# A routed network's first product, for two tiles at once instead of one

## The chip, the cores and the metric

The kernel runs on one core of one Trainium2 chip. The core has five engines that run their own instruction streams and meet at semaphores: TensorE (PE in the profile; its weight loads have a row of their own, PEld), VectorE (DVE), ScalarE (ACT), GpSimd (POOL) and SyncE (SP). Matrix products go into PSUM, which has eight banks of 512 numbers of 4 bytes per partition, 128 partitions. The metric is the device time of one execution in microseconds (us); lower is better.

## The reference, cut to what matters

Four layers run on 6250 rows of 256 numbers: a mixture of graph convolutions, an attention over slices, a graph attention, and a routed network. The change is in the last one alone:

```python
def _L1_ffn_ref(x, W1, b1, Wg, bg, Wd, bd):      # C = 256, HID = 1024, E = 8
    H = gelu(xf @ W1 + b1)
    probs = softmax(H @ Wg + bg)
    assign = argmax(probs)
    for e in range(8):
        y = H @ Wd[e] + bd[e]
        out = out + where(assign == e, probs[:, e:e+1] * y, 0.0)
```

All of it is in 4-byte floats. Each row goes to one expert, the one with the largest gate.

## The kernel before

`routed_network` (line 1989) goes over the rows in tiles of 128. It makes three stages, each with a barrier at its end.

The gate pass (names with `fa_`) takes the 50 tiles in order. The routing stage between the passes sorts the rows by expert and writes them to memory. The expert pass (names with `fb_`) takes 56 steps (`ESTEPS`) of 128 sorted rows, one expert in each.

Both passes are made by one function, `hidden` (line 1896), which gets three small functions: `stage` (VectorE: takes a tile and normalises it into `rows`), `product` (TensorE: the product behind H, with Wg in the gate pass, line 2015, and with Wd of the step's expert in the expert pass, line 2173) and `consume` (VectorE: takes that product from PSUM). Between them stands what is common to both. For a tile t:

- VectorE stages it (line 2011 or 2167) into one of four slots of `rows`.
- TensorE turns it by two transposes into bank 4 or 5 (`turn`, line 1959), and ScalarE copies it to `zT` (`turn_copy`, line 1935).
- TensorE multiplies it with W1 (line 1973): eight chunks m of 128 hidden units, two halves k of the 256 inputs. The weights stand still and the 128 columns of `zT` stream, into banks 0 and 1 for even tiles, 2 and 3 for odd ones. A product in 4-byte floats is two matmul instructions in the trace, so a tile has 32 of them.
- ScalarE makes the Gelu of each chunk from PSUM into `hT` (line 1943).
- TensorE makes the product behind it (`produce`): eight chunks, 16 instructions, with 8 columns in the gate pass and 256 in the expert pass, into bank 6 or 7.
- VectorE consumes it. In the gate pass that is one addition (line 2019). In the expert pass it is a register load of the expert's number from SBUF, three small operations that work out where each row goes (lines 2181 to 2183), an addition from PSUM (2185) and the scaling and adding to x (2187). GpSimd then scatters the result (line 2202).

The order is written out by hand in `body` of each engine's program. TensorE: W1 of tile t, transposes of tile t + 1, product of tile t - 1. VectorE: stage of t + 2, then consume of t - 1. `laps` (line 1884) runs the body in a loop of four tiles for most of the count. In the expert pass SyncE loads the rows of a step into one of four slots of `xr` (line 2196), after the result of the tile that had the slot before.

Of the kernel before, what the change touches and what calls it, by code (L numbers as in the profile page):

```python
# [13 lines left out]
P = 128  # L14
N = 6250
D = 256
# [1879 lines left out]
def hidden(g, c, pre, count, stage, product, consume):  # L1896
# [11 lines left out]
    def after(slot, lap, by):  # L1908
        return (slot + by) % 4, lap + (slot + by) // 4

    def vector(dve):
        def stage_of(t, slot, lap):
            wait_from(dve, turned, t - 3)
            stage(dve, t, slot, lap, rows[:, slot, :]).then_inc(staged, 1)

        def consume_of(t, slot, lap):
            wait_from(dve, produced, t + 1)
            consume(dve, t, slot, lap, lambda ins: ins.then_inc(taken, 1))

        def body(t, slot, lap):  # L1920
            if not isinstance(t, int) or t + 2 < count:
                stage_of(t + 2, *after(slot, lap, 2))
            if not isinstance(t, int) or t > 0:
                consume_of(t - 1, (slot - 1) % 4, lap - (slot == 0))

        stage_of(0, 0, 0)
        stage_of(1, 1, 0)
        laps(dve, body, count)
        consume_of(count - 1, (count - 1) % 4, (count - 1) // 4)

    def scalar(act):
        def turn_copy(t, u):
            wait_from(act, turned, t + 1)
            wait_from(act, h_done, (t - 1) * 2)
            act.copy(zT[:, u, :, :].rearrange("p k n -> p (k n)"), ps[4 + u][:, 0:2 * P]).then_inc(zt_ready, 1)  # L1935

        def body(t, slot, lap):
            u = slot % 2
            wait_from(act, produced, t - 1)
            for m in range(HC):  # L1940
                if m % 4 == 0:
                    wait_from(act, h_done, t * 2 + m // 4 + 1)
                act.activation(hT[:, u, m, :], ps[2 * u + m // 4][:, (m % 4) * P:(m % 4 + 1) * P], ACT.Gelu,  # L1943
                               bias=b1[:, m:m + 1]).then_inc(gelu_done, 1)
            if not isinstance(t, int) or t + 1 < count:
                turn_copy(t + 1, 1 - u)

        turn_copy(0, 0)
        laps(act, body, count)

    def tensor(pe):
        pe.wait_ge(g["w_loaded"], g["w_count"])

        def turn(t, slot):
            u = slot % 2
            wait_from(pe, staged, t + 1)
            wait_from(pe, zt_ready, t - 1)
            for k in range(2):
                mm = pe.transpose(ps[4 + u][:, k * P:(k + 1) * P], rows[:, slot, k * P:(k + 1) * P], ident[:, :])  # L1959
# [7 lines left out]
        def body(t, slot, lap):  # L1967
            u = slot % 2
# [10 lines left out]
            if not isinstance(t, int) or t > 0:  # L1979
# [9 lines left out]
def routed_network(g, c, out):  # L1989
# [19 lines left out]
    with ExitStack() as c2:  # L2009
        def stage(dve, t, slot, lap, to):  # L2010
            return dve.tensor_scalar(to, row(X, t), mean[:, ds(t, 1)], rstd[:, ds(t, 1)], ALU.subtract, ALU.mult)

        def product(pe, t, u, hT):
            for m in range(HC):
                mm = pe.matmul(ps[6 + u][:, 0:NE], hT[:, m, :], wg[:, m, :], start=(m == 0), stop=(m == HC - 1))
            return mm

        def consume(dve, t, slot, lap, signal):
            signal(dve.tensor_tensor(row(gates, t), ps[6 + slot % 2][:, 0:NE], bg[:, :], ALU.add))
# [131 lines left out]
    with ExitStack() as c2:  # L2151
        xr = sb("ex_rows", [P, 4, XW], F32, c2)
# [4 lines left out]
        loaded = [sem(f"ex_loaded{k}") for k in range(4)]  # L2157
# [3 lines left out]
        def pair_of(slot, lap):  # L2161

            return lap * 2 + slot // 2

        def stage(dve, t, slot, lap, to):
            wait_from(dve, loaded[slot], (lap + 1) * 16)
            return dve.tensor_scalar(to, xr[:, slot, 0:D], xr[:, slot, D + 3:D + 4], xr[:, slot, D + 4:D + 5], ALU.subtract, ALU.mult)  # L2167

        def product(pe, t, u, hT):
# [68 lines left out]
```

## Time and profile before

| | us |
|---|---|
| median of 3 runs (lowest, highest) | 6035.34 (6032.13, 6035.54) |
| the profiled execution's own time | 6036.44 |
| its span, first to last instruction | 6034.6 |
| TensorE busy in the span | 4425.4 (73%) |
| gate pass, first transpose to last product | 5229.2 to 5514.3 |
| expert pass, first transpose to last product | 5613.7 to 6023.9 |
| mean granted clock of TensorE | 0.859 of full speed |

The passes take the last 800 us of the span. A matmul's duration in the trace overlaps that of the next one, so what an instruction costs in a dense stretch is the distance between starts, over the count. The granted clock has two levels, 1.00 (2.4 GHz) and 0.50 (1.2 GHz); a window's number between them is a mean over time.

### The profile page before, as it was taken

How to read it: one execution, taken by the hardware profiler on the slowest of the kernel's cores; microseconds unless marked ns; L12 is line 12 of the kernel's file. 1: busy time of each engine (PE TensorE's matmuls, PEld its weight loads, DVE VectorE, ACT ScalarE, POOL GpSimd, SP SyncE). 2: the span in 40 equal slices, each digit the busy share in tenths (PEclk: the TensorE clock that was granted, in tenths of full speed). 3: DMA queues.
4: the chain of work that ended last, by engine and by line, in shares of the span. 5: the costliest groups of instructions: out<-in, count | busy, mean ns of one | idle time of the engine just before them, and what ended most of it. 6: DMA issues, size and time to landing. Idle time of an engine off the chain costs nothing. (4 is left out here: it accounts for less than half of the span.)

```text
span 6034.6 us, 79428 instructions
## 1 busy us (share of the span) xinstructions
PE 4425.4 (73%) x17851; PEld 2987.7 (50%) x17852; DVE 3389.5 (56%) x8334; ACT 2350.6 (39%) x6701; POOL 2586.3 (43%) x2713
## 2 busy tenths in 40 slices
PE   0799957676766977677766968855777777595799
PEld 0334434444444444444443445634555555495798
DVE  6898864444443554444443667456888887612222
ACT  0555633444443134444432212234555555243333
POOL 0000027777777047777775000007777777002211
PEclk9999978988887988898987989886666666797899
DMA  1000023334334123344334000024555555200110
GB/s 53 0 1 1 22 87 106 106 105 106 106 105 100 41 84 106 106 102 109 105 106 81 0 5 0 9 75 142 152 147 148 150 147 142 70 0 29 43 34 32
DMA packets 215303, 462.22 MB, mean 77 GB/s; under 512 B 66541, under 2 KB 112612, under 8 KB 214818
## 3 DMA queue, kind: packets, MB, share of 16 engines
q0 software_dynamic: 129840, 360.73, 22.4%
q1 hardware_dynamic: 85106, 97.77, 5.0%
q14 instruction: 260, 2.13, 0.1%
q8 instruction: 97, 1.59, 0.1%
HBM read 421.06 MB, written 37.90 MB: 76 GB/s over the span
## 5 line engine op out<-in xcount | busy, mean ns | idle before, releaser
L877 POOL DMA_INDIRECT sum_rows<-z_rows,row_of x1760 | 1664.3, 946 | 784.8 <-issue 334.2
L1498 POOL DMA_INDIRECT ge_rows<-h_rows,row x832 | 810.1, 974 | 1040.3 <-POOLq L824 787.0
L927 PE MATMUL banks<-sum_rows,sum_place 128*128 128x257 f32 x1760 | 584.3, 460 | 688.1 <-DMA sum_rows<-z_rows,row_of 469.6
L927 PEld LDWEIGHTS banks<-sum_rows,sum_place 128*128 128x128 f32 x1760 | 342.7, 215 | 937.3 <-DMA sum_rows<-z_rows,row_of 497.7
L906 ACT ACTIVATE sum_place<-iota_row,local_key 128x128 f32<-128x128 f32 x1760 | 536.2, 387 | 585.1 <-PE bank L927 585.1
L895 DVE TENSOR_TENSOR A<-banks,A 128x257 f32 x880 | 374.7, 426 | 653.6 <-PE banks L927 524.5
L416 PE MATMUL bank<-to_chunk,to_slot 128*128 128x440 f32 x1568 | 603.3, 541 | 116.9 <-ACT to_slot L385 105.4
L1555 PE MATMUL bank<-ge_rows,ge_place 128*128 128x264 f32 x1664 | 648.7, 548 | 6.3 <-DVE acc L1762 4.5
L927 PE MATMUL bank<-sum_rows,sum_place 128*128 128x257 f32 x1760 | 590.9, 463 | 1.3 <-DVE A L895 0.6
L895 DVE TENSOR_TENSOR A<-bank,A 128x257 f32 x880 | 374.7, 426 | 232.4 <-PE bank L927 115.0
L416 PEld LDWEIGHTS bank<-to_chunk,to_slot 128*128 128x128 f32 x1568 | 291.6, 191 | 426.7 <-issue 228.8
L1555 PEld LDWEIGHTS bank<-ge_rows,ge_place 128*128 128x128 f32 x1664 | 427.7, 275 | 106.3 <-issue 15.6
L1762 DVE TENSOR_TENSOR acc<-bank,acc 128x264 f32 x832 | 354.6, 426 | 202.4 <-PE bank L1555 147.9
L927 PEld LDWEIGHTS bank<-sum_rows,sum_place 128*128 128x128 f32 x1760 | 395.3, 232 | 128.2 <-DVE A L895 55.8
L732 DVE SCALAR_TENSOR_TENSOR Z<-bank,mix,Z 128x256 f32<-128x256 f32 (+1 forms) x600 | 290.2, 484 | 297.2 <-PE bank L807 268.2
L313 DVE TENSOR_SCALAR to_chunk<-step_row,chunk_of,value 128x440 f32<-128x440 f32 x784 | 383.7, 503 | 76.4 <-PE bank L416 75.8
L807 PE MATMUL bank<-own_W,own_zT 128*128 128x512 f32 x800 | 382.1, 621 | 0.0
L383 ACT ACTIVATE to_slot<-iota_row,less_slot 128x128 f32<-128x128 f32 x784 | 239.6, 388 | 346.8 <-PE bank L416 206.4
L461 POOL DMA_INDIRECT rows_flat<-pairs,chunk_u x7 | 7.1, 1009 | 765.0 <-DVE chunk_u L478 761.5
L763 ACT COPY own_zT<-bank 128x256 f32<-128x256 f32 x100 | 37.2, 372 | 633.6 <-PE bank L792 633.6
L908 ACT ACTIVATE sum_place<-sum_place,ones 128x1024 f32<-128x1024 f32 x220 | 252.6, 1148 | 7.3
L1595 ACT ACTIVATE ge_place<-iota_row,key 128x128 f32<-128x128 f32 x832 | 253.8, 388 | 0.1
(398 smaller groups left out, 6571.7 us busy)
## 6 DMA issues: line engine op xcount, KB each, us to landing
sum_rows<-z_rows,row_of POOLq DMA_INDIRECT x1760, 2.7
ge_key_row<-key_rows SPq DMA_DIRECT2D x52, 512.0 KB
ge_tables<-run_tables SPq DMA_DIRECT2D x416, 32.0 KB
ge_rows<-h_rows,row POOLq DMA_INDIRECT x832
wd<-in_L_ffn_Wd SPq DMA_DIRECT2D x8, 1024.0 KB
ex_rows<-routed_rows SPq DMA_DIRECT2D x56, 130.5 KB, 2.1
h_rows<-ga_new SPq DMA_DIRECT2D x50, 136.0 KB, 1.7
z_rows<-Z SPq DMA_DIRECT2D x2, 3200.0 KB, 10.9
```

What stands on the lines that cost most here:

```text
L313: dve.tensor_scalar(to_chunk[:, n % GROUP, :], step_row[:, :], chunk_of[:, q, j:j + 1], value[:, n:n + 1], ALU.is_equal, ALU.mult).then_in ...
L416: pe.matmul(sort_banks[q][:, 0:PSTEPS], to_slot[:, n // GROUP % LAPS, n % GROUP, :], to_chunk[:, n % GROUP, :], start=(j == 0), stop=(j == ...
L732: ins = dve.scalar_tensor_tensor(out=z, in0=product_banks[u][k // 2][:, (k % 2) * D:(k % 2 + 1) * D], scalar=mix[:, ds(t, 1), k:k + 1].rea ...
L807: mm = pe.matmul(product_banks[u][h][:, :], zT[:, u, k, :], W0[:, k, 2 * h:2 * h + 2, :].rearrange("p k d -> p (k d)"), start=(k == 0), st ...
L877: pool.indirect_dma_start(out=ring_rows[:, slot, 0:D], out_offset=None, in_=g["z_rows"][layer][:, :], in_offset=bass.IndirectOffsetOnAxis( ...
L895: dve.tensor_tensor(here, sums[k % 4][:, 0:D + 1], here, ALU.add).then_inc(adds, 1)
L906: act.activation(place[:, half % SLOTS, k, :], g["iota_row"][:, :], ACT.Abs, bias=keys[:, n:n + 1]).then_inc(distances, 1)
L927: pe.matmul(sums[k % 4][:, 0:D + 1], place[:, half % SLOTS, k, :], ring_rows[:, n % (QUADS * QUAD), :], start=True, stop=True).then_inc(su ...
L1498: pool.indirect_dma_start(out=rows[:, u % RING, k, :], out_offset=None, in_=h_rows[:, :], in_offset=bass.IndirectOffsetOnAxis(ap=row_of[:, ...
L1555: pe.matmul(sums[k % 4][:, 0:HW], place[:, u % 2, k, :], rows[:, u % RING, k, 0:HW], start=True, stop=True).then_inc(summed, 1)
L1595: act.activation(place[:, u % 2, k, :], g["iota_row"][:, :], ACT.Abs, bias=local_key[:, n:n + 1]).then_inc(distances, 1)
L1762: dve.tensor_tensor(here, sums[k % 4][:, 0:HW], here, ALU.add).then_inc(adds, 1)
```

## The change

Both passes take two tiles, a pair, at once up to the Gelu. `zT` holds the columns of two tiles side by side, so a matmul with W1 streams 256 columns and a pair has 32 instructions of them where two tiles had 64. A bank holds two chunks of 256 columns, so all eight chunks take banks 0 to 3: one set, where there were two of two banks. W1 of a pair now waits, chunk by chunk, for the Gelus of the pair before. The products behind H and their consumers stay one per tile, with the same instructions. ScalarE makes 8 Gelus of 128x256 for a pair (16 of 128x128 before) and one copy of 128x512. The loops of TensorE, ScalarE, VectorE and SyncE are written out. The rows of the expert pass have eight slots in `xr` instead of four. Every tile of a pair is still staged and turned by itself, but VectorE's and TensorE's orders are new.

```diff
@@ hidden @@
-    zT = sb(pre + "zT", [P, 2, 2, P], F32, c)
-    hT = sb(pre + "hT", [P, 2, HC, P], F32, c)
+    zT = sb(pre + "zT", [P, 2, 2, 2 * P], F32, c)
+    hT = sb(pre + "hT", [P, 2, HC, 2 * P], F32, c)
...
+        def stage_of(t):
+            wait_from(dve, turned, t // 2 - 1)
+            stage(dve, t, rows[:, t % 4, :]).then_inc(staged, 1)
+
+        def consume_of(t):
+            dve.wait_ge(produced, t + 1)
+            consume(dve, t, lambda ins: ins.then_inc(taken, 1))
+
+        for t in range(4):
+            stage_of(t)
+        for p in range(pairs):
+            if p > 0:
+                consume_of(2 * p - 2)
+            if p + 2 < pairs:
+                stage_of(2 * p + 4)
+            if p > 0:
+                consume_of(2 * p - 1)
+            if p + 2 < pairs:
+                stage_of(2 * p + 5)
+        consume_of(count - 2)
+        consume_of(count - 1)
...
+        def turn_copy(p):
+            act.wait_ge(turned, p + 1)
+            wait_from(act, h_done, (p - 1) * HC)
+            act.copy(zT[:, p % 2, :, :].rearrange("p k n -> p (k n)"), ps[4 + p % 2][:, :]).then_inc(zt_ready, 1)
+
+        turn_copy(0)
+        for p in range(pairs):
+            wait_from(act, produced, (p - 1) * 2)
             for m in range(HC):
-                if m % 4 == 0:
-                    wait_from(act, h_done, t * 2 + m // 4 + 1)
-                act.activation(hT[:, u, m, :], ps[2 * u + m // 4][:, (m % 4) * P:(m % 4 + 1) * P], ACT.Gelu,
-                               bias=b1[:, m:m + 1]).then_inc(gelu_done, 1)
-            if not isinstance(t, int) or t + 1 < count:
-                turn_copy(t + 1, 1 - u)
-
-        turn_copy(0, 0)
-        laps(act, body, count)
+                act.wait_ge(h_done, p * HC + m // 2 * 2 + 2)
+                act.activation(hT[:, p % 2, m, :], ps[m // 2][:, m % 2 * 2 * P:(m % 2 + 1) * 2 * P], ACT.Gelu, bias=b1[:, m:m + 1]).then_inc(gelu_done, 1)
+                if m == 3 and p + 1 < pairs:
+                    turn_copy(p + 1)
...
+        def turn(p):
+            wait_from(pe, zt_ready, p - 1)
+            for a in range(2):
+                t = 2 * p + a
+                pe.wait_ge(staged, t + 1)
+                for k in range(2):
+                    mm = pe.transpose(ps[4 + p % 2][:, (2 * k + a) * P:(2 * k + a + 1) * P], rows[:, t % 4, k * P:(k + 1) * P], ident[:, :])
             mm.then_inc(turned, 1)
 
-        def produce(t, u):
-            wait_from(pe, gelu_done, (t + 1) * HC)
+        def produce(t):
+            wait_from(pe, gelu_done, (t // 2 + 1) * HC)
             wait_from(pe, taken, t - 1)
-            product(pe, t, u, hT[:, u, :, :]).then_inc(produced, 1)
-
-        def body(t, slot, lap):
-            u = slot % 2
-            wait_from(pe, zt_ready, t + 1)
-            wait_from(pe, gelu_done, (t - 1) * HC)
+            product(pe, t, hT[:, t // 2 % 2, :, t % 2 * P:(t % 2 + 1) * P]).then_inc(produced, 1)
+
+        turn(0)
+        for p in range(pairs):
+            if p + 1 < pairs:
+                turn(p + 1)
+            pe.wait_ge(zt_ready, p + 1)
             for m in range(HC):
+                if m % 2 == 0:
+                    wait_from(pe, gelu_done, (p - 1) * HC + m + 2)
                 for k in range(2):
-                    mm = pe.matmul(ps[2 * u + m // 4][:, (m % 4) * P:(m % 4 + 1) * P], w1[:, k, m * P:(m + 1) * P], zT[:, u, k, :],
+                    mm = pe.matmul(ps[m // 2][:, m % 2 * 2 * P:(m % 2 + 1) * 2 * P], w1[:, k, m * P:(m + 1) * P], zT[:, p % 2, k, :],
                                    start=(k == 0), stop=(k == 1))
-                if m % 4 == 3:
-                    mm.then_inc(h_done, 1)
-            if not isinstance(t, int) or t + 1 < count:
-                turn(t + 1, (slot + 1) % 4)
-            if not isinstance(t, int) or t > 0:
-                produce(t - 1, 1 - u)
-
-        turn(0, 0)
-        laps(pe, body, count)
-        produce(count - 1, (count - 1) % 2)
+                mm.then_inc(h_done, 1)
+            if p > 0:
+                produce(2 * p - 2)
+                produce(2 * p - 1)
+        produce(count - 2)
+        produce(count - 1)
...
@@ routed_network, expert pass @@
-        xr = sb("ex_rows", [P, 4, XW], F32, c2)
+        KEPT = 8
+        xr = sb("ex_rows", [P, KEPT, XW], F32, c2)
...
+        def stage(dve, t, to):
+            kept = t % KEPT
+            dve.wait_ge(loaded[kept], (t // KEPT + 1) * 16)
+            return dve.tensor_scalar(to, xr[:, kept, 0:D], xr[:, kept, D + 3:D + 4], xr[:, kept, D + 4:D + 5], ALU.subtract, ALU.mult)
...
+            for t in range(ESTEPS):
+                wait_from(sp, result_ready, t - KEPT + 2)
                 first = sp.value_load(step_tables[0:1, 0, ds(t, 1)], min_val=0, max_val=(NT - 1) * P)
-                sp.dma_start(xr[:, slot, :], routed_rows[ds(first, P), :]).then_inc(loaded[slot], 16)
-            laps(sp, body, ESTEPS)
+                sp.dma_start(xr[:, t % KEPT, :], routed_rows[ds(first, P), :]).then_inc(loaded[t % KEPT], 16)
```

Where the instructions stand, on the two engines that wait for each other. First TensorE in the gate pass before: tiles 1 to 3, in the head ahead of the loop. L1973 is the product with W1, L1959 the transposes, L2015 the product with the gates; x16 and x8 count products, each two matmul instructions in the trace.

```order
L1973 MATMUL bank2<-fa_zT,w1 128x128 x8
L1973 MATMUL bank3<-fa_zT,w1 128x128 x8
L1959 MATMUL bank4<-ident,fa_rows 128x128 x2
L2015 MATMUL bank6<-wg,fa_hT 128x8 x8
L1973 MATMUL banks01<-fa_zT,w1 128x128 x16
L1959 MATMUL bank5<-ident,fa_rows 128x128 x2
L2015 MATMUL bank7<-wg,fa_hT 128x8 x8
```

The same engine and pass in the changed kernel, a pair in the middle (L1956 are the transposes, L2011 the product with the gates):

```order
L2011 MATMUL bank6<-wg,fa_hT 128x8 x8
L2011 MATMUL bank7<-wg,fa_hT 128x8 x8
L1956 MATMUL bank5<-ident,fa_rows 128x128 x4
L1973 MATMUL banks01<-fa_zT,w1 128x256 x8
L1973 MATMUL bank2<-fa_zT,w1 128x256 x4
L1973 MATMUL bank3<-fa_zT,w1 128x256 x4
L2011 MATMUL bank6<-wg,fa_hT 128x8 x8
```

The transposes stood between the product with W1 and the product behind H; now they stand behind both products of a pair and ahead of W1, and the products of two tiles stand in a row.

VectorE at the beginning of the gate pass, before (L2011 stages a tile, L2019 consumes one):

```order
L2011 TENSOR_SCALAR fa_rows<-X,ln3_mean,ln3_rstd 128x256 x4
L2019 TENSOR_TENSOR gates<-bank6,bg 128x8
L2011 TENSOR_SCALAR fa_rows<-X,ln3_mean,ln3_rstd 128x256
L2019 TENSOR_TENSOR gates<-bank7,bg 128x8
L2011 TENSOR_SCALAR fa_rows<-X,ln3_mean,ln3_rstd 128x256
```

And in the changed kernel (L2007 stages, L2015 consumes):

```order
L2007 TENSOR_SCALAR fa_rows<-X,ln3_mean,ln3_rstd 128x256 x6
L2015 TENSOR_TENSOR gates<-bank6,bg 128x8
L2007 TENSOR_SCALAR fa_rows<-X,ln3_mean,ln3_rstd 128x256
L2015 TENSOR_TENSOR gates<-bank7,bg 128x8
L2007 TENSOR_SCALAR fa_rows<-X,ln3_mean,ln3_rstd 128x256
```

Staging and consuming take turns as before. Behind the consume of tile 1 stood the stage of tile 5; now it is that of tile 7, the second tile of pair 3.

## Rows read from the trace of the kernel before

**Rows 1.** The page, busy time of each engine (share of the span)

```profile
PE 4425.4 (73%) x17851; PEld 2987.7 (50%) x17852; DVE 3389.5 (56%) x8334; ACT 2350.6 (39%) x6701; POOL 2586.3 (43%) x2713
```

**Rows 2.** Busy time by stretch: one of the gate pass, one of the expert pass

```profile
core 0: us, PE busy (x) PEld busy (x) DVE busy (x) ACT busy (x) POOL busy (x), PEclk, DMA share, GB/s
5300.00:5350.00 50.00, 50.00 (x450) 50.00 (x450) 5.22 (x18) 22.88 (x81) 0.00 (x0) 1.00 0.00 0
...
5750.00:5800.00 50.00, 50.00 (x349) 47.19 (x348) 12.94 (x42) 17.09 (x62) 6.22 (x7) 1.00 0.10 29
```

**Rows 3.** Timeline, gate pass: start us, us, engine line op, count, idle before

```profile
5354.04 1.85 PE L2015 MATMUL bank<-wg,fa_hT 128*128 128x8 f32 x16
...
5355.75 3.82 PE L1973 MATMUL banks<-fa_zT,w 128*128 128x128 f32 x32
5356.04 0.17 DVE L2019 TENSOR_TENSOR gates<-bank,bg 128x8 f32 x1 [4.91 <-PE bank L2015]
5356.30 0.41 DVE L2011 TENSOR_SCALAR fa_rows<-X,ln_mean,ln_rstd 128x256 f32 x1
...
5361.32 1.92 PE L1973 MATMUL bank<-fa_zT,w 128*128 128x128 f32 x15
```

**Rows 4.** Timeline, expert pass, TensorE

```profile
5752.48 3.73 PE L1973 MATMUL bank<-fb_zT,w 128*128 128x128 f32 x32
...
5756.27 3.62 PE L2173 MATMUL bank<-wd,fb_hT 128*128 x16
...
5759.73 3.73 PE L1973 MATMUL banks<-fb_zT,w 128*128 128x128 f32 x32
```

**Rows 5.** Timeline, end of the expert pass

```profile
6016.87 7.07 PE L2173 MATMUL bank<-wd,fb_hT 128*128 x32
...
6024.63 0.21 DVE L2181 TENSOR_SCALAR ex_target<-ex_rows,expert_of 128x1 f32<-128x1 f32 x1 [1.50 <-PE bank L2173]
...
6025.83 0.48 DVE L2187 SCALAR_TENSOR_TENSOR ex_result<-ex_result,ex_rows 128x256 f32<-128x256 f32 x1
```

**Rows 6.** Timeline, beginning of the expert pass

```profile
5613.14 0.41 DVE L2167 TENSOR_SCALAR fb_rows<-ex_rows 128x256 f32<-128x256 f32 x1 [14.07 <-DMA ex_rows<-routed_rows]
5613.66 0.29 PEld L1959 LDWEIGHTS bank<-ident,fb_rows 128*128 128x128 f32 x2 [89.50 <-issue]
...
5616.56 0.41 DVE L2167 TENSOR_SCALAR fb_rows<-ex_rows 128x256 f32<-128x256 f32 x1 [0.68 <-DMA ex_rows<-routed_rows]
...
5621.97 3.84 PE L1973 MATMUL bank<-fb_zT,w 128*128 128x128 f32 x32 [1.27 <-ACT fb_zT L1935]
```

**Rows 7.** Timeline, end of the gate pass: two products in a row

```profile
5510.02 4.25 PE L2015 MATMUL bank<-wg,fa_hT 128*128 128x8 f32 x32
```

**Rows 8.** Busy time by stretch, end of the gate pass

```profile
5510.00:5512.00 2.00, 2.00 (x21) 2.00 (x19) 0.10 (x1) 1.14 (x4) 0.00 (x0) 1.00 0.00 0
5512.00:5513.00 1.00, 1.00 (x10) 1.00 (x10) 0.07 (x1) 0.00 (x0) 0.00 (x0) 0.92 0.00 0
5513.00:5514.00 1.00, 1.00 (x6) 1.00 (x6) 0.00 (x0) 0.00 (x0) 0.00 (x0) 0.50 0.00 0
```

**Rows 9.** Busy time by stretch: first W1 product of the expert pass; mixture stage

```profile
5614.80:5618.60 3.80, 3.78 (x17) 3.79 (x18) 0.83 (x2) 1.26 (x1) 0.00 (x0) 0.50 0.18 53
5618.80:5622.00 3.20, 1.93 (x19) 1.69 (x17) 0.00 (x0) 2.38 (x9) 0.00 (x0) 1.00 0.00 0
...
925.30:928.70 3.40, 3.40 (x8) 2.21 (x8) 1.28 (x3) 0.51 (x1) 2.49 (x4) 0.51 0.35 107
```

**Rows 10.** Mixture stage: TensorE behind two waits (timeline), and a stretch's busy time

```profile
925.17 1.90 PE L927 MATMUL banks<-sum_rows,sum_place 128*128 128x257 f32 x4 [3.02 <-issue]
...
1125.12 1.11 PE L927 MATMUL banks<-sum_rows,sum_place 128*128 128x257 f32 x4 [3.00 <-DMA sum_rows<-z_rows,row_of]
...
1126.00:1130.00 4.00, 1.10 (x6) 0.61 (x4) 1.64 (x4) 0.00 (x0) 2.97 (x4) 1.00 0.41 98
```

**Rows 11.** Groups of instructions, 5650 to 6000 us: count | busy us, mean ns | idle

```profile
L1943 ACT ACTIVATE fb_hT<-banks,b 128x128 f32<-128x128 f32 x192 | 54.8, 368 | 112.8 <-PE banks L1973 112.8
...
L2167 DVE TENSOR_SCALAR fb_rows<-ex_rows 128x256 f32<-128x256 f32 x48 | 19.8, 413 | 142.3 <-DMA ex_rows<-routed_rows 142.3
L1935 ACT COPY fb_zT<-bank 128x256 f32<-128x256 f32 x48 | 18.6, 388 | 0.0
```

More of the change, by code:

```diff
@@ L1902, in hidden @@
     rows = sb(pre + "rows", [P, 4, D], F32, c)
-    zT = sb(pre + "zT", [P, 2, 2, P], F32, c)
-    hT = sb(pre + "hT", [P, 2, HC, P], F32, c)
+    zT = sb(pre + "zT", [P, 2, 2, 2 * P], F32, c)
+    hT = sb(pre + "hT", [P, 2, HC, 2 * P], F32, c)
     staged, turned, zt_ready, h_done, gelu_done, produced, taken = (
         sem(pre + n) for n in ("staged", "turned", "zt_ready", "h_done", "gelu_done", "produced", "taken"))
-    def after(slot, lap, by):
-        return (slot + by) % 4, lap + (slot + by) // 4
+    pairs = count // 2
@@ L1911, in vector @@
     def vector(dve):
[L1912 to L1918, printed above, removed]
-        def body(t, slot, lap):
-            if not isinstance(t, int) or t + 2 < count:
-                stage_of(t + 2, *after(slot, lap, 2))
-            if not isinstance(t, int) or t > 0:
-                consume_of(t - 1, (slot - 1) % 4, lap - (slot == 0))
@@ L1926, in vector @@
[L1926 to L1929, printed above, removed]
-    def scalar(act):
[L1932 to L1937, printed above, removed]
-            u = slot % 2
-            wait_from(act, produced, t - 1)
-            for m in range(HC):
-                if m % 4 == 0:
-                    wait_from(act, h_done, t * 2 + m // 4 + 1)
-                act.activation(hT[:, u, m, :], ps[2 * u + m // 4][:, (m % 4) * P:(m % 4 + 1) * P], ACT.Gelu,
-                               bias=b1[:, m:m + 1]).then_inc(gelu_done, 1)
-            if not isinstance(t, int) or t + 1 < count:
-                turn_copy(t + 1, 1 - u)
-        turn_copy(0, 0)
-        laps(act, body, count)
+        def stage_of(t):
+            wait_from(dve, turned, t // 2 - 1)
+            stage(dve, t, rows[:, t % 4, :]).then_inc(staged, 1)
@@ L1951, in tensor @@
     def tensor(pe):
         pe.wait_ge(g["w_loaded"], g["w_count"])
[L1954 to L1959, printed above, removed]
+        def turn(p):
[5 more added lines that the diff above has]
+                    mm = pe.transpose(ps[4 + p % 2][:, (2 * k + a) * P:(2 * k + a + 1) * P], rows[:, t % 4, k * P:(k + 1) * P], ident[:, :])
@@ L2009, in routed_network, with product, consume @@
     with ExitStack() as c2:
-        def stage(dve, t, slot, lap, to):
+        def stage(dve, t, to):
             return dve.tensor_scalar(to, row(X, t), mean[:, ds(t, 1)], rstd[:, ds(t, 1)], ALU.subtract, ALU.mult)
-        def product(pe, t, u, hT):
+        def product(pe, t, hT):
             for m in range(HC):
-                mm = pe.matmul(ps[6 + u][:, 0:NE], hT[:, m, :], wg[:, m, :], start=(m == 0), stop=(m == HC - 1))
+                mm = pe.matmul(ps[6 + t % 2][:, 0:NE], hT[:, m, :], wg[:, m, :], start=(m == 0), stop=(m == HC - 1))
             return mm
-        def consume(dve, t, slot, lap, signal):
-            signal(dve.tensor_tensor(row(gates, t), ps[6 + slot % 2][:, 0:NE], bg[:, :], ALU.add))
+        def consume(dve, t, signal):
+            signal(dve.tensor_tensor(row(gates, t), ps[6 + t % 2][:, 0:NE], bg[:, :], ALU.add))
         programs = hidden(g, c2, "fa_", NT, stage, product, consume)
@@ L2156, in routed_network, with stage, product @@
         own, result_ready, target_ready = (sem("ex_" + n) for n in ("own", "result_ready", "target_ready"))
-        loaded = [sem(f"ex_loaded{k}") for k in range(4)]
+        loaded = [sem(f"ex_loaded{k}") for k in range(KEPT)]
         scattered = [sem(f"ex_scattered{u}") for u in range(2)]
         pool_passed = sem("ex_pool_passed")
[L2161 to L2169, printed above, removed]
+        def stage(dve, t, to):
+            kept = t % KEPT
+            dve.wait_ge(loaded[kept], (t // KEPT + 1) * 16)
+            return dve.tensor_scalar(to, xr[:, kept, 0:D], xr[:, kept, D + 3:D + 4], xr[:, kept, D + 4:D + 5], ALU.subtract, ALU.mult)
+        def product(pe, t, hT):
             e = pe.value_load(step_tables[0:1, 1, ds(t, 1)], min_val=0, max_val=NE - 1)
```

19 lines of the change are left out of this document (7 added, 12 removed).

## The prediction, made before the changed kernel ran

> **What bounds the kernel now.** I read the page's busy shares first. TensorE is busy for 73% of the whole span [rows 1], which says nothing of the end, so I went to the two passes that the change touches. In both, TensorE is busy for 50.00 of 50 us at clock 1.00, VectorE for 5 to 13, ScalarE for 17 to 23, GpSimd for at most 6 [rows 2]. The passes are bound by TensorE's stream and by nothing else, so a cheaper instruction there is worth its whole price, and any wait put into that stream costs its whole length. There is barely any transfer in them [rows 2].
>
> What an instruction costs is the distance between starts. In the gate pass a tile takes 5361.32 - 5355.75 = 5.57 us for 32 instructions with W1, 2 transposes and 16 gate products: 50 instructions, 111.4 ns each, the products of 8 columns no cheaper than those of 128 [rows 3]. In the expert pass a tile takes 5759.73 - 5752.48 = 7.25 us; 34 instructions at 111.4 ns are 3.79, and the other 3.46 us are 16 instructions that stream 256 columns: 216 ns each [rows 4].
>
> **W1, 256 columns wide.** Removed from each pair are 64 instructions of 128 columns, 7.13 us; added are 32 of 256 columns, 32 x 216 = 6.92 us. All of it is on the path: -0.21 us for each pair, -5.3 us for 25 pairs and -5.9 us for 28. That is small, since wide columns are paid by the column: half the instructions, almost twice the price.
>
> **The order of staging, a wait that is added.** At the beginning of a pair's turn TensorE now makes the transposes of the next pair. Those of its second tile need a stage that stands in VectorE's stream behind the consume of the tile whose product TensorE has only just finished: stage of tile 7 behind consume of tile 1, needed at once by the transposes of pair 3. Before, that stage had the W1 product of a whole tile and more ahead of its use. Everything in TensorE's stream (W1 of the pair, its products) is queued behind that transpose. It holds for pair 3 (counted from 0) to the last: 22 in the gate pass, 25 in the expert pass; the first stages are made ahead.
>
> - Gate pass: the next matmul could start at 5355.75. The addition that consumes starts at 5356.04, the stage at 5356.30 and ends at 5356.71 [rows 3]. From the end of a stage to the weight load it releases are 0.11 us (5613.55 to 5613.66, [rows 6]), then 0.03 to the matmul: 5356.85. Two transposes of the pair's first tile (0.22 us) run in the meantime. So the hole is 5356.85 - 5355.97 = 0.88 us. The written-out code has no register instructions for the tile's number between the two; I take 0.85. 22 x 0.85 = +18.7 us. Bounds: 0.7 and 1.0, so 15 to 22.
> - Expert pass: the end of the kernel has two products in a row with their consume behind, as each pair will have. TensorE's last matmul ends at 6023.94; the first operation of the consume starts 0.69 later (the register load lies in this), its last one ends at 6026.31 [rows 5]. The stage takes 0.41 more, then 0.14: 6026.86. The next matmul could have started 0.16 ahead of the printed end (5759.89 against 5759.73, [rows 4]), 6023.78, and with two transposes 6024.00. The hole is 2.86 us; 25 x 2.86 = +71.5 us. Bounds: 2.6 and 3.3, so 65 to 83.
>
> **The clock.** At the end of the gate pass before, 32 gate products stand in a row, 4.25 us [rows 7]. Between the W1 products of the steady pass only 16 stand, and the clock is 1.00 there [rows 2]. In the row of 32 it fell: 1.00 until 5512, 0.92 and then 0.50, with TensorE and its weight loads busy throughout [rows 8]. What TensorE did before the fall was products of 8 columns alone; I read it so that a long row of these doesn't hold the clock. In the changed kernel every pair of the gate pass has such a row of 32 (3.57 us) with the hole of 0.85 behind it, longer than that row. So I expect a fall to 1.2 GHz about once in each of 22 pairs. What one costs: the spell at half clock lasts 3.8 us and more of W1 work in one place, 3.4 in another [rows 9]; the work done in it is half, so 1.7 to 1.9 us are lost, less what falls into the hole. I take 1.7: +37.4 us. Bounds: 0 (it never falls) and twice that, spells of double length.
> By the Trainium skill (TensorE: Matmul & The Clock Gate, "Why this matters for your kernels") the clock drops when TensorE stands idle for long between bursts of matmuls. Holes of 0.85 us would then leave the gate pass at full clock and the sum 37 us lower; the fall at 5512.9 came with the engine never idle, so here the row speaks against leaning on it.
> In the expert pass the products are wide, and only the hole of 2.86 us counts. The mixture stage has waits of TensorE of that length: behind one of 3.02 us the clock is 0.51, behind one of 3.00 it stays 1.00 [rows 9, 10]. Between never and 25 falls (0 and +43) I take 5, since TensorE is dense on both sides here and was not there: +8.5 us.
>
> **What is hidden.** ScalarE has 8 Gelus of 256 columns and a copy of 512 for a pair. The nearest rows are 368 ns for 128 columns and 388 ns for a copy of 256 [rows 11]; even at 0.6 us each that is 5.4 us in a pair of 11 to 17. The one set of banks makes W1 wait for the last Gelus of the pair before, which end about 1.5 us behind its W1, while two products of at least 3.57 us stand between: hidden; without that cover it would cost 1.5 us a pair. The deeper slots of the rows take away a wait of VectorE (142.3 us over 48 stages, [rows 11]) that TensorE never felt. GpSimd and SyncE have room [rows 2].
> Heads: each pass had one hole of 1.27 us before its second W1 [rows 6], which goes. In the expert pass W1 now stands behind the transposes of tile 3, whose stage ends at 5616.97 [rows 6]: W1 starts near 5617.5 instead of 5614.8. Together with a longer first copy: +1 us.
>
> **The sum**, against the profiled execution's 6036.4 us: gate pass -5.3 + 18.7 + 37.4 = +50.8; expert pass -5.9 + 71.5 + 8.5 = +74.1; heads +1. That is +125.9: 6162.3. The median of the runs is 1.1 below the profiled one: 6161 us.
>
> **Rivals.**
> - The clock holds in both passes, as a hole under a microsecond suggests: 6161 - 46 = 6115 us. Against it stands [rows 8].
> - The clock falls in every pair of the expert pass too, and stays low twice as long in the gate pass: + 34 + 37 = 6232 us; one of the two gives about 6195. For it: the fall behind 3.02 us, and that at half clock the row of gate products itself takes twice as long.
> - The added wait isn't there, since VectorE gets to the stage in time: then only W1 and the clock count, 6161 - 90 = 6071 us. The order of the instructions speaks against it.
> - Faster: wide instructions with W1 are bound by their weight loads, not by their columns. For it: 8 and 128 columns cost the same 111.4 ns, and PEld is busy for 50.00 of 50 us [rows 2, 3]. At 111.4 ns a pair saves 3.57 us, 53 pairs 189 instead of 11: 5983 us. It decides once an instruction takes less than about 142 ns, since the holes and the clock cost 137 us over 53 pairs of 32. Against it: 216 ns for the same width in [rows 4].
> By the Trainium skill (the same page, "Back-to-back issue gap"), a stream of weight loads and matmuls takes 81 ns each at 128 columns and 131 at 512. An estimate from these: twice the columns for at most 1.6 times the price, under 180 ns here, which would lower the sum by some 60 us. The trace of this case does not agree at 256 columns.
>
> **Chances.** Forecast (6135 to 6185 us) 0.57; clock holds 0.16; more falls 0.20; no wait 0.04; cheap wide columns 0.03. Below 0.2% (12 us) a measurement of this kernel can't tell a difference. Slower 0.96, the same 0.01, faster 0.03. The range runs from just below the rival with the full clock to the middle of that with more falls: 6108 to 6212 us.
>
> **What the profile after would show.** Distance of starts of W1's instructions 216 ns (with 140 the fourth rival is right). In the timeline, the second tile's transposes behind the stage, with TensorE idle for about 0.85 us in the gate pass and 2.9 in the expert pass, once a pair; VectorE's stage no longer waits for a load. The mean clock of the gate pass well under 1.00, near 0.88, that of the expert pass above 0.97. The forecast is wrong if a pair of the gate pass takes 11.7 us (the clock holds) rather than about 13.4, or a pair of the expert pass more than 18.5 rather than 17.1 to 17.4.

## The result, and the profile after

The changed kernel takes 6142.11 us (median of 3 runs, 6138.37 to 6142.62) against 6035.34: a ratio of 1.0177, with an interval of 1.0154 to 1.0200. It is slower, by 107 us. The forecast was 6161 us, with a range of 6108 to 6212. Medians, lowest and highest values and ratios are those of undisturbed runs: one of the ten runs of the kernel in "Stage ahead of consume" took 15652 us at a mean clock of 0.27, and no number here rests on it.

Both profiled executions cut into four stretches, by the first transpose and the last product of each pass (us):

| | before | after | difference |
|---|---|---|---|
| ahead of the gate pass (its first transpose) | 5229.2 | 5239.2 | +9.9 |
| gate pass | 285.0 | 315.9 | +30.9 |
| between the passes | 99.4 | 99.5 | +0.1 |
| expert pass | 410.3 | 475.0 | +64.8 |
| behind the expert pass | 10.7 | 10.7 | 0 |

The difference is 105.7 us: 95.7 of it in the two passes, and 10 us in stages that the change doesn't touch.

The busy shares of the page after, beside [rows 1]:

```profile
PE 4444.7 (72%) x16155; PEld 2941.9 (48%) x16155; DVE 3381.1 (55%) x8333; ACT 2284.5 (37%) x6224; POOL 2586.5 (42%) x2713
```

TensorE has 1696 matmuls fewer (32 for each of 53 pairs) and is busy 19 us longer. Counts of instructions are no measure here: wide ones take about twice as long.

Busy time by stretch: the gate pass and the expert pass, first of before, then of after. The columns are those of [rows 2]; PEclk is the granted clock.

```profile
5229.20:5514.30 285.10, 283.22 (x2500) 282.52 (x2500) 27.84 (x98) 128.50 (x451) 0.00 (x0) 0.98 0.05 17
5613.70:6023.90 410.20, 408.46 (x2800) 384.40 (x2800) 101.70 (x330) 143.81 (x505) 53.09 (x54) 0.99 0.10 33
```

```profile
5239.10:5555.10 316.00, 309.35 (x1700) 274.79 (x1700) 23.88 (x99) 97.27 (x226) 0.00 (x0) 0.89 0.05 16
5654.50:6129.60 475.10, 410.13 (x1904) 354.14 (x1904) 97.20 (x330) 108.78 (x253) 53.31 (x55) 0.99 0.09 29
```

The passes lose in two different ways. In the expert pass TensorE stands idle: 65 of 475 us, where it was 2 of 410, at a clock that is as high as before. In the gate pass it is idle for only 6.7 us, but its busy time rose by 26 us while it had less to do: the clock fell to 0.89 in the mean. By the trace's clock records 66.7 us of that pass run at half clock, against 8.6 before.

One turn of the gate pass in the timeline of after (start, duration, engine, line, operation; at the end the idle time ahead and its releaser):

```profile
5384.93 3.63 PE L2011 MATMUL bank<-wg,fa_hT 128*128 128x8 f32 x32
5388.42 0.42 PE L1956 MATMUL bank<-ident,fa_rows 128*128 128x128 f32 x2
5388.60 0.17 DVE L2015 TENSOR_TENSOR gates<-bank,bg 128x8 f32<-128x8 f32 x1 [1.30 <-PE bank L2011]
5388.68 0.41 DVE L2007 TENSOR_SCALAR fa_rows<-X,ln_mean,ln_rstd 128x256 f32<-128x256 f32 x1
5389.15 0.44 PE L1956 MATMUL bank<-ident,fa_rows 128*128 128x128 f32 x2 [0.31 <-DVE fa_rows L2007]
5389.42 5.31 PE L1973 MATMUL banks<-fa_zT,w 128*128 128x256 f32 x16
5394.56 3.62 PE L1973 MATMUL bank<-fa_zT,w 128*128 128x256 f32 x16
5398.02 3.63 PE L2011 MATMUL bank<-wg,fa_hT 128*128 128x8 f32 x32
```

Here is the added wait: 32 gate products, two transposes, then TensorE waits for the stage (L2007) behind the consume (L2015) of the product that it has just finished. The two transposes are over 0.22 us after 5388.42, the next start is 5389.15: a hole of 0.51 us. The first transposes of two pairs without a fall of the clock stand 11.40 us apart here, and 10.87 in the kernels below that have no hole: 0.53 us a pair. Then comes the second loss: the same 16 instructions with W1 take 5.31 us in one row and 3.62 in the next. The clock in three stretches of that turn:

```profile
5386.00:5388.00 2.00, 2.00 (x20) 2.00 (x20) 0.48 (x2) 0.00 (x0) 0.00 (x0) 1.00 0.03 8
5390.00:5393.00 3.00, 3.00 (x9) 2.38 (x8) 0.00 (x0) 0.38 (x2) 0.00 (x0) 0.50 0.00 0
5393.60:5396.60 3.00, 3.00 (x16) 2.64 (x15) 0.00 (x0) 1.42 (x4) 0.00 (x0) 1.00 0.00 0
```

Full in the row of gate products, half behind it (9 matmuls in 3 us instead of about 14), full again: a spell of 3.4 us.

The same place in the expert pass, where consuming is five operations:

```profile
5896.11 7.07 PE L2167 MATMUL bank<-wd,fb_hT 128*128 x32
5903.02 0.38 PE L1956 MATMUL bank<-ident,fb_rows 128*128 128x128 f32 x2
5903.85 0.21 DVE L2175 TENSOR_SCALAR ex_target<-ex_rows,expert_of 128x1 f32<-128x1 f32 x1 [1.45 <-PE bank L2167]
5905.05 0.48 DVE L2181 SCALAR_TENSOR_TENSOR ex_result<-ex_result,ex_rows 128x256 f32<-128x256 f32 x1
5905.45 0.41 DVE L2161 TENSOR_SCALAR fb_rows<-ex_rows 128x256 f32<-128x256 f32 x1
5905.91 0.44 PE L1956 MATMUL bank<-ident,fb_rows 128*128 128x128 f32 x2 [2.52 <-DVE fb_rows L2161]
5906.19 3.62 PE L1973 MATMUL banks<-fb_zT,w 128*128 128x256 f32 x16
```

From 5903.24 (two transposes behind 5903.02) to 5905.91 are 2.67 us. What the hole costs is read from the distance of pairs, two rows of products in the middle of the pass:

```profile
5845.14 7.07 PE L2167 MATMUL bank<-wd,fb_hT 128*128 x32
5862.13 7.07 PE L2167 MATMUL bank<-wd,fb_hT 128*128 x32
```

They stand 16.99 us apart, and 14.25 in the kernel below that has no hole (5811.55 and 5825.80 there): 2.74 us a pair, the 2.67 of the hole and a little behind it. W1 behind this hole takes 3.62 us: the clock holds, though the hole is five times as long.

The waits of the two passes of after (total, times, longest):

```profile
PE bank L1956 <- DVE fa_rows L2007: 66.8, 22, 60.3
PE bank L1956 <- DVE fb_rows L2161: 154.4, 29, 89.5
```

The longest of each is the wait ahead of the pass. Without it 6.5 us are left in the gate pass and 64.9 in the expert pass. Printed ends of matmuls lie some 0.16 us late, which is why 0.31 stands for 0.51 and 2.52 for 2.67.

### The profile page after: what moved, and what is told of

Its sections match the earlier page's. It is cut to its first block and busy times, and to the rows that moved or that the text cites. A ratio compares the mean times of both kernels' runs of the same rounds, so it can differ in the third digit from the quotient of the medians.

```text
span 6140.3 us, 74201 instructions
## 1 busy us (share of the span) xinstructions
PE 4444.7 (72%) x16155; PEld 2941.9 (48%) x16155; DVE 3381.1 (55%) x8333; ACT 2284.5 (37%) x6224; POOL 2586.5 (42%) x2713
```

## The experiments

The theory: TensorE loses by two things that the new order makes, and the width of W1 is a small gain. (1) The stage of a pair's second tile stands behind the consume of a product just finished: a hole in each pair. (2) In the gate pass the two products stand in one row of 32 narrow matmuls; the clock falls behind it. Rivals: the hole alone brings the clock down; or the row alone; or another part of the change (the loops written out, the one set of banks) costs the time.

Four kernels ran on one chip together with the kernel before (6035.5 us, 25 runs), four more on another (6047.31 us, 20 runs; there the four traced kernels come to the first looped row norm, at 3511.8 us before, 4.1 to 9.5 us later, though nothing ahead of it differs; the kernel before was timed there but not traced). Totals are compared within such a group, passes across them: these take the same on both, 274.4 and 404.7 us against 274.3 and 404.7 for one order.

### Stage ahead of consume

```diff
         for p in range(pairs):
-            if p > 0:
-                consume_of(2 * p - 2)
             if p + 2 < pairs:
                 stage_of(2 * p + 4)
+                stage_of(2 * p + 5)
             if p > 0:
+                consume_of(2 * p - 2)
                 consume_of(2 * p - 1)
-            if p + 2 < pairs:
-                stage_of(2 * p + 5)
```

> The changed kernel with one edit: VectorE stages both tiles of pair p + 2 ahead of its two consumes instead of behind them. Theory (the added wait is the stage behind the consume): the hole in front of the transposes is gone in both passes. Expert pass, first transpose to last product, 475.0 us in the changed kernel and 410.3 before: now about 404. Gate pass, 315.9 and 285.1: the holes (22 of 0.5 us) go, but the 32 gate products still stand in a row, so if these alone bring the clock down it still falls in about half the pairs, about 293 us. Rival (the hole, not the row, brings the clock down): gate pass at 1.00 throughout, about 276. Second rival (the hole comes from something other than VectorE's order, as the wider ScalarE work or the one set of banks): both passes stay as in the changed kernel. Whole: about 6038, plus up to 10 us for the stages ahead of the gate pass, which ran 9.9 us later in the changed kernel's profile.

Measured: 6048.02 us, a ratio of 1.0021 (1.0011 to 1.0031). Expert pass and total came as expected, and the gate pass took 4 us more than the 293. The two passes:

```profile
5238.20:5535.70 297.50, 297.36 (x1700) 270.33 (x1700) 24.12 (x98) 97.29 (x226) 0.00 (x0) 0.91 0.05 17
5635.50:6038.90 403.40, 402.04 (x1904) 352.63 (x1904) 99.73 (x330) 108.77 (x253) 53.32 (x55) 0.99 0.11 34
```

TensorE is busy for 297.4 of 297.5 us and 402.0 of 403.4: both holes are gone, and with them 71.6 us of the expert pass (25 pairs at 2.74 us are 68.5; the rest is mostly half clock, 11.9 us there and 6.2 here, of which half is lost). So the wait was the stage behind the consume. The clock of the gate pass is still 0.91, with 51.6 us at half clock (66.7 in the changed kernel). One of its spells, with TensorE busy throughout:

```profile
5406.00:5409.40 3.40, 3.40 (x32) 3.40 (x32) 0.58 (x4) 0.36 (x1) 0.00 (x0) 1.00 0.00 0
5409.60:5412.60 3.00, 3.00 (x9) 2.38 (x8) 0.20 (x1) 0.00 (x0) 0.00 (x0) 0.50 0.01 3
```

A row of 32 gate products and not one idle moment, and the clock falls behind it. The hole isn't needed. But it falls behind about half of these rows only, and no run shows what tells the two halves apart.

### Stage ahead of consume, and the products apart

The edit above, and in TensorE's order:

```diff
                 mm.then_inc(h_done, 1)
+                if m == 3 and p > 0:
+                    produce(2 * p - 2)
             if p > 0:
-                produce(2 * p - 2)
                 produce(2 * p - 1)
```

The first product of the pair before now stands in the middle of W1, so 16 gate products are the longest row up to the last pair; at the end of the pass 48 stand in a row.

> As the run before, and TensorE makes the product of a pair's first tile between the two halves of W1 (behind chunk 3) and that of its second tile at the end, so that 16 gate products stand in a row as before the change. Theory (a long row of 8-column products brings the clock down): clock 1.00 through the gate pass, which takes about 276 us; expert pass about 404. The whole is then about 15 us under the kernel before, 6021, less whatever the stages ahead lose. Rival (the clock falls for the wide W1 instructions or the written-out code): gate pass as in the run before, near 293.

Measured: 6028.99 us (6026.61 to 6029.94), a ratio of 0.9988 (0.9979 to 0.9998): not to be told from no change by the bound of 0.2%. The passes, and a turn of the gate pass:

```profile
5237.80:5512.20 274.40, 274.31 (x1700) 253.00 (x1700) 24.05 (x98) 97.25 (x226) 0.00 (x0) 0.99 0.06 19
5611.80:6016.50 404.70, 403.40 (x1904) 353.52 (x1904) 99.65 (x330) 108.76 (x253) 53.30 (x55) 0.99 0.11 34
```

```profile
5387.32 1.85 PE L2010 MATMUL bank<-wg,fa_hT 128*128 128x8 f32 x16
5389.02 0.64 PE L1954 MATMUL bank<-ident,fa_rows 128*128 128x128 f32 x4
5389.50 3.62 PE L1971 MATMUL banks<-fa_zT,w 128*128 128x256 f32 x16
5392.95 1.85 PE L2010 MATMUL bank<-wg,fa_hT 128*128 128x8 f32 x16
5394.66 3.70 PE L1971 MATMUL bank<-fa_zT,w 128*128 128x256 f32 x16
5398.19 1.85 PE L2010 MATMUL bank<-wg,fa_hT 128*128 128x8 f32 x16
```

4.7 us of the pass are at half clock, 4.1 at its head and the rest at its end, behind the long row; in between both rows of W1 take their 3.6 to 3.7 us. A pair takes 5398.19 - 5387.32 = 10.87 us, the pass 274.4 where before had 285.1. Same width, same banks as in the changed kernel, and 41.5 us less in the gate pass: the added cost was the order alone.

### Only the products apart

The second edit without the first: the hole stays, the row of 32 goes.

> The changed kernel with TensorE's order split as above (the product of a pair's first tile behind chunk 3 of W1), VectorE's order left as changed. Theory (hole and clock are two costs): the holes stay, 22 of 0.5 us and 25 of 2.67 us, the row of gate products is 16, and the clock holds in nearly all of the gate pass: 276 + 11 = 287 us. Expert pass 475 as in the changed kernel. Whole about 6113, plus the shift ahead. Rival (the hole brings the clock down in the gate pass): above 300 there.

Measured: 6132.66 us, 1.0158 (1.0141 to 1.0175). This expectation missed in the gate pass (287 us), and its rival came true:

```profile
5238.70:5542.70 304.00, 297.04 (x1700) 265.95 (x1700) 23.98 (x99) 97.09 (x226) 0.00 (x0) 0.93 0.05 17
```

```profile
5395.05 0.41 PE L1956 MATMUL bank<-ident,fa_rows 128*128 128x128 f32 x2
5395.77 0.44 PE L1956 MATMUL bank<-ident,fa_rows 128*128 128x128 f32 x2 [0.31 <-DVE fa_rows L2008]
5396.05 5.31 PE L1973 MATMUL banks<-fa_zT,w 128*128 128x256 f32 x16
```

The same hole of 0.5 us (5395.27 to 5395.77), now behind 16 narrow products, and W1 behind it again takes 5.31 us in about half of the pairs: 41.0 us of the pass at half clock. So neither the row nor the hole is the single cause. In the expert pass 475 us were expected and 479.0 measured:

```profile
5642.30:6121.30 479.00, 413.92 (x1904) 357.50 (x1904) 97.32 (x330) 108.53 (x253) 53.34 (x55) 0.98 0.09 29
```

```profile
5671.59 0.44 PE L1956 MATMUL bank<-ident,fb_rows 128*128 128x128 f32 x2 [2.53 <-DVE fb_rows L2162]
5671.86 5.31 PE L1973 MATMUL banks<-fb_zT,w 128*128 128x256 f32 x16
```

The hole is the same as in the changed kernel, but the clock falls behind three of them instead of one, behind the last for twice as long (20.4 us at half clock against 11.9, of which half is lost: the 4 us).

The four kernels differ in two switches, VectorE's order (hole) and TensorE's (row), each set both ways. Side by side, with the gate pass worked out from them: 274.3 us without either, 22 x 0.50 for the holes, and half of the additional time at half clock:

| gate products in a row | hole | us at half clock | spells behind the head | worked out | measured |
|---|---|---|---|---|---|
| 16 | none | 4.7 | 0 | | 274.3 |
| 16 | 0.5 | 41.0 | about 11 | 274.3 + 11 + 18.2 = 303.5 | 303.9 |
| 32 | none | 51.6 | about 12 | 274.3 + 23.4 = 297.7 | 297.4 |
| 32 | 0.5 | 66.7 | 16 to 17 | 274.3 + 11 + 31.0 = 316.3 | 315.9 |

The sum holds within 0.4 us each time (with 0.53 us for a hole, within 1.1). Half-clock time costs half of itself, and the falls by row and by hole overlap: 36 and 47 us apart, 62 together. For the changed kernel this puts 11 us on holes and 31 on the clock; the two orders can't be added up as single prices.

### Width alone

The kernel with stage first and products apart, but W1 narrow (the rest of the change kept, the one set of banks too):

```diff
-                for k in range(2):
-                    mm = pe.matmul(ps[m // 2][:, m % 2 * 2 * P:(m % 2 + 1) * 2 * P], w1[:, k, m * P:(m + 1) * P], zT[:, p % 2, k, :],
-                                   start=(k == 0), stop=(k == 1))
+                for a in range(2):
+                    for k in range(2):
+                        mm = pe.matmul(ps[m // 2][:, (m % 2 * 2 + a) * P:(m % 2 * 2 + a + 1) * P], w1[:, k, m * P:(m + 1) * P], zT[:, p % 2, k, a * P:(a + 1) * P],
+                                       start=(k == 0), stop=(k == 1))
```

> The run e2_split_gate with W1 128 columns wide again: 64 instructions a pair instead of 32, in the same banks and the same order. Theory (a wide instruction costs 216 ns, two narrow ones 223): 0.21 us more for each of 53 pairs; gate pass 274.3 + 5.3 = 279.6, expert pass 404.7 + 5.9 = 410.6, whole 6040. Rival (the width is worth nothing, what e2_split_gate gained came from the heads and the order): 274 and 405, 6029.

Measured: 6054.86 us, 1.0011 (1.0001 to 1.0020); 6040 was expected, for the first chip. The passes, and the last stretch of the gate pass by itself:

```profile
5240.50:5523.20 282.70, 282.58 (x2500) 282.26 (x2500) 24.10 (x98) 97.08 (x226) 0.00 (x0) 0.98 0.06 19
5622.60:6033.30 410.70, 409.19 (x2800) 383.34 (x2800) 99.68 (x330) 108.56 (x253) 53.25 (x55) 0.99 0.11 34
```

```profile
5517.40:5523.20 5.80, 5.80 (x28) 5.73 (x28) 0.17 (x1) 0.00 (x0) 0.00 (x0) 0.50 0.00 0
```

```profile
5493.27 1.85 PE L2011 MATMUL bank<-wg,fa_hT 128*128 128x8 f32 x16
5504.38 1.85 PE L2011 MATMUL bank<-wg,fa_hT 128*128 128x8 f32 x16
```

A pair of the gate pass takes 5504.38 - 5493.27 = 11.11 us, 0.24 more than the wide one's 10.87; one of the expert pass 14.49 (5805.87 to 5820.36), 0.24 more than 14.25. That is 6.0 us for 25 pairs and 6.7 for 28. The passes agree once half clock is taken out: the gate pass took 8.3 us more, of which (9.6 - 4.7) / 2 = 2.4 are half clock at its end, where 48 gate products stand in a row; the expert pass took 6.0 more with less half clock (7.5 us against 8.9), so 6.7. The distances of 111.4 and 216 ns said 0.21 a pair. This is all that wide columns bring here. The one set of banks shows no cost: TensorE is idle for 0.1 and 1.5 us in these passes, and a pair takes what two tiles took before (2 x 5.57 us).

### The 10 us ahead of the passes

Every kernel so far reached the gate pass late (5237.9 to 5239.2 on the first chip, before 5229.2), though nothing ahead of it was touched. The kernel before with all four loops of the passes written out, and nothing else (VectorE's line is shown, the other three are alike):

```diff
+def apart(eng, body, count):
+    for t in range(count):
+        body(t, t % 4, t // 4)
...
-        laps(dve, body, count)
+        apart(dve, body, count)
```

> The kernel before with its loops in both passes written out on VectorE, ScalarE, TensorE and SyncE, nothing else. Theory: writing out is worth nothing to TensorE's stream, gate pass 285 and expert pass 410 us. What it tells apart is the 9.9 us that the stages ahead of the gate pass lost in the changed kernel. If the length of the code behind decides how fast earlier loops run (their place in the instruction stream), the loop of the row norm at line 588 takes another time here too, 24 us instead of 19 at the graph attention, and the whole is near 6045. Rival: the shift comes from run to run, and the whole is 6035.

Measured: 6043.4 us, 1.0012 (1.0003 to 1.0022). The total is under the bound of 0.2%, but the trace shows where the time went: both passes take 285.0 and 410.3 us, as before, and the gate pass starts at 5238.3. Written-out loops bring the 9 us, and nothing in the passes. Most of them lie in a group of VectorE from 3930 to 3990 us, the row norm of the graph attention (count, busy us, mean ns, idle before by releaser), of before and of after:

```profile
L588 DVE BATCH_NORM_STATS2 ln_stats<-X x50 | 18.6, 418 | 1.7 <-PEq L80 1.7
```

```profile
L588 DVE BATCH_NORM_STATS2 ln_stats<-X x50 | 18.8, 418 | 6.9 <-issue 5.1 <-PEq L80 1.7
```

This loop of 25 turns, two operations each, has after each turn but the last a hole in which VectorE waits for nothing that the trace shows; the timeline of after:

```profile
3948.21 0.75 DVE L588 BATCH_NORM_STATS2 ln_stats<-X  x2 [0.21 <-issue]
3949.17 0.75 DVE L588 BATCH_NORM_STATS2 ln_stats<-X  x2 [0.21 <-issue]
```

24 holes, 5.1 us in all: the loop takes 24.0 us instead of 18.6. The rest of the 9.9 us are steps of about 0.4 to 1.1 us at several places between 3500 and 4250 us, and their cause is not shown. The other two looped norms take 18.6 us in both kernels. Is it VectorE's own program? The kernel before with VectorE's two passes alone written out:

> The kernel before with the loops of both passes written out on VectorE alone. Theory (the norm's loop runs on VectorE, and the length of VectorE's own instruction stream decides where it comes to lie): the norm of the graph attention takes 24.1 us as in e3_before_written_out. Rival (the other engines' streams decide): 18.7. The passes stay at 285.0 and 410.3.

Measured in one run: 6054.96 us, against 6047.31. The loop takes 24.0 us again, with the same 5.1 us of "issue", and the passes 285.1 and 410.3. From the first looped norm to the gate pass are 1726.5 us (3521.05 to 5247.5), against 1717.4 in the kernel before (3511.82 to 5229.2). Writing out VectorE's own passes is enough to bring the hole, and 9.1 us in all.

Then the row norm's loop written out (all three uses of it), first in the kernel before:

```diff
-        with dve.Fori(0, NT // 2) as i:
-            for u in range(2):
-                measure(dve, i * 2 + u)
+        for t in range(NT):
+            measure(dve, t)
```

> The kernel before with the row norms' loop written out and the passes as before. There the loop has no holes (18.7 us three times), so theory: no gain from this by itself, whole within 2 us of 6035. Rival (any change of the stream's length moves the other loops too): several us to either side.

Measured: 6038.8 us, 0.9984 (0.9974 to 0.9994). No gain was expected, and 8.5 us were measured, under the bound of 0.2% but seen in the trace: a miss. All three norms take 16.4 us each, 2.2 less than the undisturbed loop of 18.6:

```profile
L587 DVE BATCH_NORM_STATS2 ln_stats<-X 128x6 f32<-128x256 f32 x50 | 16.4, 419 | 1.0 <-PEq L80 1.0
```

Three times 2.2 are 6.6 us of the 8.5, and from the first looped norm to the gate pass the trace shows 6.8 less than before (1710.6). And last, the same edit on top of the best order, which should avoid the hole and take the gain:

> The run e2_split_gate with the loop of the row norms (line 588, two tiles a turn) written out too, in all three stages that use it. Theory (a place effect: in the graph attention that loop took 24.1 us in every kernel whose passes are written out, 18.7 before, with a hole of 0.21 us at each turn's end): without a loop there is no such hole, that norm takes 18.7 us or less, and the whole is 5 us under e2_split_gate, 6024. Rival (the holes come from somewhere else, as a transfer beside it): 24 us again, 6029.

Measured: 6023.71 us (6016.95 to 6025.94) against 6047.31, a ratio of 0.9960 (0.9946 to 0.9974). It beats both kernels: 24 us less than before. Its passes are 274.3 and 404.7 us. The 6024 us that were expected came by chance: they meant the first chip, and on this one the kernel before takes 12 us more. Against before 17 us were gained over the run without this edit, where 5 were expected. The first looped norm of the kernel before, of the best order, and of the best order with this edit:

```profile
3511.82 18.62 DVE L588 BATCH_NORM_STATS2 ln_stats<-X  x50 [0.34 <-DVE logit_b L1023]
3510.39 18.62 DVE L588 BATCH_NORM_STATS2 ln_stats<-X  x50 [0.34 <-DVE logit_b L1023]
3516.56 16.43 DVE L587 BATCH_NORM_STATS2 ln_stats<-X 128x6 f32<-128x256 f32 x50
```

From there to the gate pass are 1727.4 us in the best order (to 5237.8) and 1709.2 with the edit (to 5225.8): 18.2 less. The norms account for 12.0 of them (24.0 - 16.4, and twice 2.2); the other 6 lie in stages that the edit doesn't touch, as the rest of the 9.9 did.

## Why the prediction came out as it did

Both losses that the prediction named are there: the wait for the stage behind the consume, and a fall of the clock in the gate pass. The total lies 19 us from the forecast. But several steps were off, in both directions, and the total came out better than its terms by luck: its terms are together 30 us above what the two passes lost, and 9.9 us that no term held went the other way.

- **W1, -5.3 and -5.9 us.** Measured by the width alone: 6.0 and 6.7. The rival by which wide instructions cost no more than narrow ones is out. Twice the columns cost 216 ns against 111.4, 1.9 times as much. By the Trainium skill (TensorE: Matmul & The Clock Gate, "Back-to-back issue gap") a stream of weight loads and matmuls takes about 81 ns each at 128 columns and 131 at 512; an estimate from these is at most 1.6 times as much for twice the columns. The trace doesn't agree.
- **The hole of the gate pass, 0.85 us and +18.7.** Mis-sized: it is 0.51 us in the timeline and 0.53 by the distance of pairs, and 22 of them are +11 to +12. From [rows 3] it took 0.26 us from the start of the addition to the start of the stage; in the written-out program this is 0.08 (5388.60 to 5388.68 above). From the end of the stage to the matmul it took 0.14 us, measured are 0.06, and the addition starts 0.11 us earlier beside the transposes' end. The prediction named the missing register instructions and took off only 0.03 for them. The true value lies below its lower bound of 0.7.
- **The clock of the gate pass, 22 falls and +37.4.** 16 to 17 spells of about 3.4 us, and +29 against the 8.6 us at half clock of the kernel before (+31 against the 4.7 of the kernel without hole and row). The price of a spell was right; once in every pair was too often. The reading of [rows 8], that a long row of narrow products alone lets the clock fall, is shown by the kernel with its holes removed. But it was half of it: the hole of half a microsecond does so too, behind only 16 such products. The prediction gave the hole no fall of its own. Its rival, a clock that holds (6115 us), is out. In the kernel with its holes removed no idle time went ahead of the falls. By the Trainium skill (the same page, "Why this matters for your kernels") it is long idle gaps between bursts of matmuls that bring the clock down. The trace doesn't agree: its 51.6 us at half clock came with 0.1 us of idle time.
- **The hole of the expert pass, 2.86 us and +71.5.** 2.67 us in the timeline and 2.74 by the distance of pairs, 68.5 for 25 of them. The consume itself is as forecast: 1.68 us from the start of its first operation to the end of its last. But the stage starts 0.08 us ahead of that end (5905.45 against 5905.53), where the prediction put it behind, and the rest is again the shorter way from the stage to the matmul.
- **The clock of the expert pass, 5 falls and +8.5.** One fall: 11.9 us at half clock against 6.2 without the hole, 2.9 us. The value 5 lay between rows that said 0 and 25, and was a guess; the nearer row was that of the wait of 3.00 us behind which the clock held ([rows 10]). That the number is not firm is seen in the kernel with only the products apart: the same hole, and three falls.
- **The heads, +1.** Wrong in sign: with the stage first, and so without the hole, the expert pass is 7.0 us shorter than before. Width accounts for 6.7, and half clock took 0.6 back (6.2 us against 5.0), so about 0.9 are left for the head. The hole of 1.27 us before the second W1 went, and the first W1 starts 2.7 us later, as forecast (5639.35 behind a first transpose at 5635.54, before 5614.82 behind 5613.69); but this time isn't lost, as TensorE makes the next transposes in it and is idle for 1.4 us of the pass against 1.7. In the gate pass the order without holes and without width gained 2.4 us, 2.9 with half clock taken out. So the gate pass adds up: -6.0 + 11 + 29 - 2.9 = +31.1, and +30.9 were measured.
- **What the sum lacked: +9.9 us** ahead of the gate pass. The prediction took written-out loops for a difference inside the passes only. It is in no term, and no rival spoke of it.

By pass: +50.8 forecast and +30.9 measured in the gate pass, +74.1 and +64.8 in the expert pass, and 0 and +9.9 ahead of them. The mean clock was to be near 0.88 in the gate pass and above 0.97 in the expert pass; it was 0.89 and 0.99. The steady pair was to take about 13.4 us; it is 13.09 where the clock fell (5384.93 to 5398.02). What was hidden stayed so: ScalarE's Gelus of 256 columns and the one set of banks cost nothing.

## What to carry to other kernels

Where an engine is busy all the time, read a new order by what stands directly behind what: a stage that now follows the consume of a product just made turns its whole chain into a hole, once a turn, and putting it ahead cost nothing here. Where rows of narrow matmuls stand in such a stream, try them short and without a gap behind them: in this kernel both cost clock, and the loss appears in the wide work that follows, not where it is caused. And compare the start of the changed stretch with that of before: time can move in code that nobody touched.

## What the runs showed of the hardware that was not expected

- A hole of 0.50 us behind 16 products of 8 columns is enough for the clock to fall in about half of the pairs (41.0 us at half clock against 4.7 without the hole), while 2.67 us behind 32 products of 256 columns brought one fall in 25, and the same hole behind 16 of them three.
- The clock fell with TensorE at work in every moment: 51.6 us at half clock in a pass in which it is idle for 0.1 us, in spells behind rows of 32 products of 8 columns. Behind about half of the rows the clock held.
- A loop of VectorE takes 18.6 or 24.0 us with the same 50 operations, depending on whether the passes behind it are loops or written out in VectorE's program; written out itself it takes 16.4. The hole of each turn is 210 ns, and in the undisturbed loop there is none. By the Trainium skill (Advanced Engine Details and Errata, "Control Flow Timing") a branch takes about 51 ns, and one with a comparison about 108. That the cause is where the instructions lie in memory is a guess: no run moved the loop's code by itself.
